# Row maxima of attention scores: half of the banks through ScalarE and a 16-bit tree on VectorE

### What is the reference?

```python
attn = jnp.einsum('bqc,bkc->bqk', qf * scale, kf)
...
attn = attn.reshape(B * nh, H, W, H, W) + rel_h[:, :, :, :, None] + rel_w[:, :, :, None, :]
attn = jax.nn.softmax(attn.reshape(B * nh, H * W, H * W), axis=-1)
o = attn @ vf
```

### What does the change do?

Within a batch the first four banks (`th % 8 < 4`) are read by ScalarE, which copies them as 16-bit floats into `max16`, a view of a part of `normed_or_o` that is unused at that time. The order of jobs alternates between banks for ScalarE and banks for VectorE. VectorE reduces the other four banks as before. At the end of a batch it waits for all eight banks, takes the maximum of the copies pairwise in three 16-bit steps (two rows of 1,024 down to 128 elements) and reduces the rest. There is one `max16`: ScalarE starts copying the next batch when VectorE has signalled `pair_read`.

```diff
+ORDER = (0, 4, 1, 5, 2, 6, 3, 7)
+
+def by_act(job):
+    return job[2] % NT < HT
...
-    return [("max", i // NT, i % NT + NT * late, g) for i in range(share(n - first), share(n - first + 1))]
+    return [("max", i // NT, ORDER[i % NT] + NT * late, g) for i in range(share(n - first), share(n - first + 1))]
...
-    return [("max", r, th, 0) for th in range(NT)]
+    return [("max", r, th, 0) for th in ORDER]
...
+        max16 = normed_or_o[:, (NG - 1) * T:NG * T].bitcast(F16).rearrange("p (t k) -> p t k", t=2)
...
+            def copied_maxima(jobs):          # ScalarE
+                for job in jobs:
+                    if not by_act(job):
+                        continue
+                    r, th, g = job[1:]
+                    t, h = divmod(th, 2)
+                    batch = GH * (2 * g + th // NT) + r
+                    if th % NT == 0 and batch:
+                        act.wait_ge(pair_read, batch)
+                    bank, done = begin(job)
+                    nc.scalar.activation(max16[:, t % 2, h * HALF:(h + 1) * HALF], bank[:, :], ACT.Copy).then_inc(done, 1)
...
+            copied_maxima(first_maxima(0))
             act.wait_ge(q_lo_written, 1)
...
+            copied_maxima(first_maxima(1)[:HT])
             images(0, 0, 1)
+            copied_maxima(first_maxima(1)[HT:])
             for g in range(NG):
                 for n in range(STEPS):
...
+                    copied_maxima(max_half(g, n, 0) + max_half(g, n, 1))
                     i, at_ = divmod(N, HALF_STEPS)
...
-                    dve.wait_ge(aux_full[b], c + 1)
-                    nc.vector.tensor_reduce(row_max[:, r, t, h:h + 1], AUX[b][:, :], AX.X, ALU.max).then_inc(aux_done[b], 1)
+                    if not by_act(job):
+                        dve.wait_ge(aux_full[b], c + 1)
+                        nc.vector.tensor_reduce(row_max[:, r, t, h:h + 1], AUX[b][:, :], AX.X, ALU.max).then_inc(aux_done[b], 1)
                     if th % NT == NT - 1:
 
-                        for i in range(AUXS):
+                        for i in range(NT):
                             b, c = at(("max", r, th - i, g))
                             dve.wait_ge(aux_done[b], c + 1)
-                        ts = slice(t + 1 - HT, t + 1)
-                        step(nc.vector.tensor_reduce(row_max1[:, r, ts], row_max[:, r, ts, :], AX.X, ALU.max))
+                        first = t + 1 - HT
+                        step(nc.vector.tensor_reduce(row_max1[:, r, first + 2:t + 1], row_max[:, r, first + 2:t + 1, :], AX.X, ALU.max))
+                        for width in (HALF, HALF // 2, HALF // 4):
+                            step(nc.vector.tensor_tensor(max16[:, :, 0:width], max16[:, :, 0:width], max16[:, :, width:2 * width], ALU.max))
+                        nc.vector.tensor_reduce(row_max1[:, r, first:first + 2], max16[:, :, 0:HALF // 4], AX.X, ALU.max).then_inc(pair_read, 1)
+                        dve.wait_ge(pair_read, GH * (2 * g + th // NT) + r + 1)
+                        ts = slice(first, t + 1)
                         nc.vector.tensor_scalar(ts_q2[g % 2][:, r, ts, 3 * HD:3 * HD + 1], row_max1[:, r, ts].unsqueeze(2), -1.0, None,
                                                 ALU.mult).then_inc(max_ready, 1)
```

More of the change, by code:

```diff
@@ L361, in metaformer_block @@
         v_ready = sem("v_ready")
-        max_ready = sem("max_ready")
+        max_ready, pair_read = sem("max_ready"), sem("pair_read")
         scores_full, probs_ready, pv_done, out_read = sem("scores_full"), sem("probs_ready"), sem("pv_done"), sem("out_read")
```

### Where does the old version spend its time?

One profiled execution on the slowest core, in us unless ns is written; L12 is line 12 of the kernel. 1 busy time (PEld: TensorE's weight loads), 2 busy tenths in 40 slices (PEclk: granted clock), 3 DMA queues, 4 the chain that ended last, 5 costly groups with the idle time before them and its releaser, 6 DMA issues. The chain is left out here.

```text
span 783.3 us, 11458 instructions
## 1 busy us (share of the span) xinstructions
PE 703.5 (90%) x4168; PEld 393.3 (50%) x4168; DVE 536.8 (69%) x802; ACT 360.7 (46%) x653; POOL 88.6 (11%) x120
## 2 busy tenths in 40 slices
PE   4697888998898889899988998999999999999984
PEld 3362323532333432332232555545888878888762
DVE  5899688979789888868635473563266566575665
ACT  4652434574345565344726232050365564555640
POOL 3400201010021010124001000400000000000004
PEclk9988989999999999999999799999999999999998
DMA  4127510273120257056310110582389999999745
GB/s 123 19 83 151 95 26 15 87 121 87 23 53 8 89 105 182 13 129 204 100 67 0 34 58 1 211 305 69 139 313 373 360 357 362 343 373 361 286 139 164
DMA packets 109683, 118.06 MB, mean 151 GB/s; under 512 B 59389, under 2 KB 101897, under 8 KB 109513
## 3 DMA queue, kind: packets, MB, share of 16 engines
q1 hardware_dynamic: 106537, 110.90, 44.6%
q0 software_dynamic: 2016, 6.10, 2.3%
q10 hardware_dynamic: 1088, 0.52, 0.4%
HBM read 91.06 MB, written 13.86 MB: 134 GB/s over the span
## 5 line engine op out<-in xcount | busy, mean ns | idle before, releaser
L1490 ACT ACTIVATE prob_T<-S 128x512 f32<-128x512 f32 x192 | 104.7, 596 | 130.2 <-PE S L983 130.0
L1632 DVE TENSOR_REDUCE row_max<-AUX 128x1 f32<-128x512 f32 x192 | 123.3, 684 | 34.2 <-PE AUX L964 33.2
L983 PE MATMUL S<-stack_q,stack_k 128*128 128x512 f16 x384 | 101.1, 387 | 4.5 <-issue 2.6
L964 PE MATMUL AUX<-stack_k,stack_q 128*128 128x512 f16 x192 | 73.4, 406 | 27.0 <-DVE row_max L1632 21.1
L1653 DVE SCALAR_TENSOR_TENSOR conv<-image,taps,conv 128x1024 f32<-128x1024 f32 (+2 forms) x74 | 88.1, 1191 | 12.9 <-ACT conv L1332 6.0
L1794 DVE SCALAR_TENSOR_TENSOR w_lo<-stage,w_hi 128x1536 f16<-128x1536 f32 x48 | 81.9, 1754 | 18.5 <-ACT w_hi L1422 18.5
L1873 DVE TENSOR_SCALAR hh<-gelu 128x512 f16<-128x512 f32 x69 | 29.4, 426 | 84.0 <-ACT gelu L1548 72.6
L964 PEld LDWEIGHTS AUX<-stack_k,stack_q 128*128 128x128 f16 x192 | 18.8, 99 | 109.7 <-DVE row_max L1632 50.6
L1132 PE MATMUL DEN<-w_hi,hh 128*128 128x384 f16 x204 | 66.5, 326 | 4.9 <-DVE w_lo L1794 2.4
L1422 ACT ACTIVATE w_hi<-stage 128x1536 f16<-128x1536 f32 x48 | 68.5, 1504 | 2.7 <-DMA stage<-in_L_ffn_W 2.6
L1132 PE MATMUL DEN<-w_lo,hh 128*128 128x384 f16 x204 | 66.5, 326 | 0.0
(11 more groups left out here) (239 smaller groups left out, 984.3 us busy)
## 6 DMA issues: line engine op xcount, KB each, us to landing
w<-in_L_ffn_W SPq DMA_DIRECT2D x48, 768.0 KB, 6.3
stage<-in_L_ffn_W SPq DMA_DIRECT2D x48, 768.0 KB, 7.2
rel_rows<-rel_or_w SPq DMA_DIRECT2D x12, 392.0 KB, 2.5
slot_in<-bp_row SPq DMA_DIRECT2D x15, 192.0 KB, 2.4
normed_or_o<-slot_in SPq DMA_DIRECT2D x15, 192.0 KB, 7.3
slot_out<-normed_or_o POOLq DMA_DIRECT2D x14, 192.0 KB, 5.7
rel_or_w<-rel_rows SPq DMA_DIRECT2D x20, 128.0 KB, 3.2
rel_or_w<-in_L_conv_w_qkv SPq DMA_DIRECT2D x3, 576.0 KB, 4.3
```

The lines of the kernel that those rows point to most:

```text
L964: nc.tensor.matmul(bank[:, :], stack_q1[p][:, r, t * P:(t + 1) * P], stack_k1[p][:, r, h * HALF:(h + 1) * HALF], start=True, stop=True).th ...
L983: mm = nc.tensor.matmul(S[:, u % SB, :], k[:, r, t * P:(t + 1) * P], q[:, r, h * HALF:(h + 1) * HALF], start=(k is not stack_k2), stop=(k ...
L1490: nc.scalar.activation(prob_T[:, N % PROBS, j, :], S[:, u % SB, :], ACT.Exp).then_inc(probs_ready, 1)
L1632: nc.vector.tensor_reduce(row_max[:, r, t, h:h + 1], AUX[b][:, :], AX.X, ALU.max).then_inc(aux_done[b], 1)
```

### How fast was the old version?

| what | value |
|---|---|
| time, median of 3 runs | 788.87 us (788.66 to 790.44) |
| profiled execution | 784.9 us, span 783.3 us |
| TensorE matmul busy | 703.5 us (90%) |
| VectorE busy | 536.8 us (69%) |
| ScalarE busy | 360.7 us (46%) |
| max jobs on TensorE | 192, from 72.0 to 381.2 us |
| VectorE reductions of them | 192, 123.3 us busy |

### Did it help?

Run time went up by 0.66%.

The changed kernel takes 791.93 us (median of 20 runs, 788.68 to 797.81); the kernel before took 787.55 us beside it (20 runs, 783.38 to 790.44). The ratio is 1.0066, 95% interval 1.005 to 1.0081: about 5 us slower. The profiled execution of the changed kernel, 797.81 us, is its slowest and that of before, 784.9 us, one of its fast ones, so more than half of the 12.6 us between the two profiled spans is the spread of runs.

What follows compares the result with a forecast made beforehand. TensorE was taken as the engine to be served, so only its waits count: about 13 of 21 us regained, less 5 us for the single buffer, net 8 to 9 us, giving 780 us, range 768 to 794.

Steps and rivals of the forecast that it cites:

- VectorE's saving: Per batch on VectorE: four bank reductions removed, 2.74 us, against a tree of 1.81 us; 22 us saved over 24 batches.
- TensorE's waits: TensorE before row-maximum products: about 13 of 21 us of waiting come back, as neighbouring banks drain on two engines.
- The single buffer: One 16-bit buffer: the next batch's first copy waits for the tree, exponentials queue; 0.2 us per batch, 5 us charged.
- The strongest way to slower: Tree and a convolution step hold copies, exponentials and TensorE 1 us per batch: 24 us against 13 regained, 800 us.
- 0.6 us for a copy: ScalarE's 96 added copies, each priced like its 128x512 exponential: 57 us in all, fitting into its idle time.
- The doubled rate: The tree's three 16-bit products on VectorE run at twice the 32-bit rate; given 0.85.

### Why was the prediction wrong?

It forecast 780 us, range 768 to 794. The time, 791.93 us, lies inside the range only because the range reached past the time before: the kernel became 5 us slower, not 8 faster.

**The main cause: the 16-bit tree costs as much time as taking half of the banks from VectorE brings.** The gain is there. With the three 16-bit products left out, the last reduction cut to 32 elements (so that most of ScalarE's half is left out of the maxima) and two copy buffers, the kernel took 765.47 us, ratio 0.9748: VectorE is busy 52 us less than before (484.6 against 536.8) and the time falls by 2.5%, some 20 us, 0.4 us for each microsecond. With the tree put in, all else equal, it took 790.15 us, ratio 1.0044: 39 us of VectorE time come back and cost 3.0%, 23 us, 0.6 us for each. The second buffer taken away makes it the changed kernel, 1.0066.

**Why a microsecond of tree is dearer.** The tree is one lump of 1.9 us at the end of each batch, and the negated maxima are ready only behind it. Near 103 us the next scores start 2.2 us later than before, as the maxima do. Over all batches TensorE is busy 94% of the first 2.1 us of a batch's end with the tree and two buffers, and 74% of the 1.9 us behind; without the tree it is busy 93% of both. Some 30 us of the same engine's work, spread over its bank reductions in place of the tree (a second reduction of half a bank ahead of each), took 778.62 us: 10.6 us for 30 us of VectorE, 0.35 for each. The kernel with the tree has 9.0 us more of VectorE's time than that one and is 12.7 us slower by the ratios; at the spread rate 9.0 us would cost some 3 to 4.

By TensorE's waits, the unread banks explain little of that difference. Its waits put down to VectorE's bank reductions are 24.1 us with the tree and 22.7 with the spread work, against 13.2 with neither: this part is paid for VectorE's time in either form. Only with the tree does TensorE also wait longer before scores (7.1 us, against 4.4 with the spread work and 4.5 with neither) and before the products that centre the next heads and turn their queries (8.2 us over the run, apart from waits for banks, against 2.3 in both others), and its matmuls are busy 707.3 us, against 700.7 and 695.4. These are sums of one profile each; no run takes one of them away alone, so how the price divides stays open.

**VectorE's saving: the term was too large.** The forecast took 2.74 us per batch for four reductions of 684 ns each and 1.81 us for the tree, 22 us saved. The tree took 1.89 us, close. But back-to-back reductions overlap: 192 of them filled 123.3 us, 0.64 us each, and the 96 removed took 58.0 us with them, 2.42 us per batch. The four steps of the tree depend on each other and don't overlap. So VectorE's busy time fell by 13.0 us.

**TensorE's waits: the step that failed.** The forecast had about 13 of 21.1 us before max products come back, and let the tree reach TensorE only through ScalarE's held copies, 5 us. TensorE's waits there for VectorE fell to 11.0 us, and 4.4 us for ScalarE's copies joined them; but all its waits went from 70.1 to 74.9 us over the run. What the forecast put at nothing is the rest of what the tree does to TensorE: putting it in, with two buffers, raised the waits for VectorE's bank reductions from 13.2 to 24.1 us, those before scores from 4.5 to 7.1, and the matmuls' own busy time from 695.4 to 707.3.

VectorE's idle time ahead of bank reductions grew from 34.2 to 53.0 us, more than the 13.0 us it had saved. That idle time is not itself the loss: without the tree it is 59.5 us, and that kernel is 2.5% faster than the one before. The order of the banks is a smaller part of the outcome: with four banks of ScalarE and then four of VectorE the changed kernel took 789.3 us, 1.0013 (0.9978 to 1.0048), no longer told apart from before.

**The single buffer was not the danger.** The strongest way to slower was said to be ScalarE's copies, held until the tree ends, with the exponentials behind them. ScalarE does wait 35.3 us so, but a second buffer took that wait away and moved the ratio only from 1.0066 to 1.0044, with overlapping intervals: ScalarE had most or all of that time to spare. Nor were the copies the cost: narrowed to an eighth of the columns, in the kernel without a tree, they gave ScalarE 34 us and the time 2.6 us by the medians (4.8 by the ratios), within the intervals. The forecast's 0.6 us for a copy was right: 96 took 602 ns each.

**The doubled rate held.** The products took 692, 453 and 320 ns for 1,024, 512 and 256 elements, where 32-bit ones took 1,222 and 687. The reduction behind them gained nothing from 16 bits: 420 ns for 256 elements, and 421 ns for 256 32-bit elements read from a bank. The Trainium skill (VectorE: DVE Perf Modes, the tier table) has two-tensor operations at twice the rate in 16 bits and reductions at the plain rate in 16 as in 32 bits; the trace agrees with both.

### What carries over to other kernels?

Price work moved off an engine by what the chain gets for it: here removing reductions that each free a buffer, and overlap, brought 0.4 us per microsecond, and adding a dependent lump ahead of a result that others wait for cost 0.6. Compare the busy time that a row of back-to-back operations fills, not their mean duration, with the durations of a dependent chain. Where two engines take turns over a few buffers, read both sides' waits, and sum all waits of the engine that sets the time: its waits at one place fell here by 10 us while the sum rose. Longer idle time of the other engine alone is no loss. No run here spread the tree's own steps over the batch; the cheaper spread work suggests that as the next try.

### What did the runs show that was not expected?

TensorE's clock moved with the waits. With the same 4,168 matmuls and two buffers its busy time was 707.3 us with the tree, at a mean granted clock of 0.963, and 695.4 us at 0.974 without it; from 230 to 280 us the changed kernel had 0.91 where the one before had 0.97. In one place of the changed kernel TensorE stood idle from 170.0 to 173.2 us, waiting for the transposed maxima. The granted clock was 1.00 until 172 us, fell while the engine stood idle, and was 0.50 from 174 to 178 us, the lower of its two levels (1.2 in place of 2.4 GHz); from 180 us on, with TensorE busy since, it was 1.00 again. Four products for scores took 1.89 us behind the wait and 1.04 us later:

```profile
173.18 1.89 PE L992 MATMUL S<-stack_q,stack_k 128*128 128x512 f16 x4 [3.22 <-DMA stack_q<-ts_q]
...
180.68 1.04 PE L992 MATMUL S<-stack_q,stack_k 128*128 128x512 f16 x4
```

So a stall can be paid for again in slower products behind it: of the 26.1 us between the spans with the tree and without it (790.1 and 764.0), 11.9 are matmul time, with the overlap of matmuls included. The Trainium skill (TensorE: Matmul & The Clock Gate, Part 1) says that the engine's default is the throttled clock and that activity releases it; the trace agrees, with 0.50 behind the idle stretch and 1.00 again once products had run.
